# A transformer block on eight cores: FFN products interleaved, V's scratch in whole rows, x loaded by another queue

**Profiler page.** How to read it: one execution, slowest core, us unless ns; L and a number is a source line. 1 busy time by engine, 2 the same in 40 slices (tenths; PEclk the granted TensorE clock), 3 DMA queues, 4 the chain that set the end, 5 groups by cost and what they waited for, 6 DMA issues and landing times.

```text
span 3686.8 us, 45287 instructions; the slowest of 8 cores (3673.9 to 3686.8 us)
## 1 busy us (share of the span) xinstructions
PE 2930.7 (79%) x14338; PEld 1301.9 (35%) x14338; DVE 2464.1 (67%) x4170; ACT 1393.8 (38%) x1794; POOL 314.3 (9%) x878
## 2 busy tenths in 40 slices
PE   0866647676666782999999999999999999999997
PEld 0332223233332340334434433433433433443443
DVE  1444444445554644788888788788788778888876
ACT  0565536666666450322322222222232232232232
POOL 1000000000000000111111111111111111111110
PEclk9978878888788896999999999999999999999999
DMA  9588875887777426344344344344334334434422
GB/s 152 103 170 160 169 135 125 132 155 142 151 132 138 76 47 191 59 83 81 66 84 86 61 86 83 64 82 83 70 77 83 75 72 83 80 67 83 86 58 61
DMA packets 864877, 367.64 MB, mean 100 GB/s; under 512 B 806464, under 2 KB 820800, under 8 KB 863232
## 3 DMA queue, kind: packets, MB, share of 16 engines
q1 hardware_dynamic: 829552, 280.57, 42.1%
q10 hardware_dynamic: 27648, 75.51, 7.7%
q0 software_dynamic: 7440, 8.66, 1.7%
HBM read 196.88 MB, written 75.50 MB: 74 GB/s over the span
## 4 chain that ended last, share of the span: by engine, by line
PE 39%; DVE 26%; issue 11%; DMA 11%; ACT 6%; SPq 5%; POOL 1%; DVEq 1%; ACTq 0%; POOLq 0%
PE pF L475 15%; PE pH L463 13%; PE pj L368 6%; DMA tT<-tn 4%; DVE hb L796 4%; PE pY L449 4%; DMA vscr<-vn 4%; DVE gm L801 4%; ACT gi L595 3%; SPq L198 2%; DVE gq L816 2%; SPq L191 1%; DVE pT L663 1%; PE pj L383 1%; DVE bnz L767 1%
## 5 line engine op out<-in xcount | busy, mean ns | idle before, releaser
L463 PE MATMUL pH<-w,uT 128*128 128x512 fp8e4 x4096 | 939.7, 380 | 178.0 <-DVE hb L796 161.2
L475 PE MATMUL pF<-w,gT 128*128 128x512 fp8e4 x4096 | 896.7, 380 | 5.7 <-DMA gT<-gi 5.7
L590 ACT ACTIVATE hb<-hb 128x512 f32<-128x512 f32 x512 | 321.5, 628 | 1439.1 <-DVE hb L796 1439.1
L368 PE MATMUL pj<-tT,wq 128*128 128x512 bf16 x2048 | 515.5, 412 | 163.3 <-DMA tT<-tn 92.7
L463 PEld LDWEIGHTS pH<-w,uT 128*128 128x128 bf16 x4096 | 384.2, 98 | 723.4 <-issue 301.1
L475 PEld LDWEIGHTS pF<-w,gT 128*128 128x128 bf16 x4096 | 401.2, 98 | 490.9 <-issue 9.2
L796 DVE SCALAR_TENSOR_TENSOR hb<-pH,k,b1b 128x512 f32<-128x512 f32 x512 | 378.4, 739 | 6.9 <-PE pH L463 6.6
L368 PEld LDWEIGHTS pj<-tT,wq 128*128 128x128 bf16 x2048 | 201.7, 104 | 461.9 <-issue 292.8
L801 DVE TENSOR_REDUCE gm<-hb 128x1 f32<-128x512 f32 x512 | 347.4, 678 | 15.0 <-ACT hb L590 15.0
L408 PE MATMUL pO<-pT,vh 128*64 128x128 bf16 x1024 | 59.6, 283 | 284.4 <-DVE oT L673 159.8
L383 PE MATMUL pj<-wq,tT 128*128 128x512 bf16 x1024 | 261.7, 414 | 16.4 <-DVE vn L639 9.6
(11 more groups left out here) (89 smaller groups left out, 2579.8 us busy)
## 6 DMA issues: line engine op xcount, KB each, us to landing
xs<-x SPq DMA_DIRECT2D x128, 256.0 KB
wst<-w1T ACTq DMA_DIRECT2D x64, 512.0 KB
wst<-w2T ACTq DMA_DIRECT2D x64, 512.0 KB
xb<-x SPq DMA_DIRECT2D x128, 256.0 KB, 4.2
out<-fb SPq DMA_DIRECT2D x128, 256.0 KB, 3.4
vscr<-vn SPq DMA_DIRECT2D x128, 128.0 KB, 3.3
vh<-vscr SPq DMA_DIRECT2D x64, 256.0 KB, 4.3
oscr<-oT SPq DMA_DIRECT2D x8, 2048.0 KB, 9.1
```

The source lines that it names most:

```text
L368: ins = t.matmul(pj[:, n % 2, :], wq[:, et, 128 * k:128 * k + 128], tT[st % 2][:, et, :], start=(et == 0), stop=(et == 7))
L463: ins = t.matmul(pH[:, n % 4, :], uT[b % 2][:, et, :], w1[:, et, 512 * ch:512 * ch + 512], start=(et == 0), stop=(et == 7))
L475: ins = t.matmul(pF[:, 512 * half:512 * half + 512], gT[c % 2][:, kt, :], w2[:, kt, 512 * half:512 * half + 512], start=(kt == 0), stop=(k ...
L590: s.activation(hb[:, 512 * c:512 * c + 512], hb[:, 512 * c:512 * c + 512], ACT.Gelu).then_inc(SM["gE"], 1)
```

**Starting point.**

| | before |
|---|---|
| median of 3 runs | 3683.44 us (3678.23 to 3883.12) |
| profiled execution | 3688.38 us, span 3686.8 us on the slowest core |
| busy, whole span | PE 2930.7 us (79%), DVE 2464.1 (67%), ACT 1393.8 (38%), POOL 314.3 (9%) |
| chain that ended last | PE 39%, DVE 26%, issue 11%, DMA 11%, ACT 6%, SP's queue 5% |
| PE busy, 900 to 1100 us (attention) | 138.23 of 200 us, granted clock 0.83 |
| PE busy, 2500 to 3000 us (FFN) | 461.62 of 500 us, granted clock 1.00 |
| DVE busy, the same two stretches | 102.55 of 200 us; 410.30 of 500 us |
| DMA share, the same two stretches | 0.79; 0.40 |

**Task.**

```python
def _L0_attn_ref(x, Wqkv, bqkv, Wo, bo):        # H = 16 heads, D = 64
    b, n, e = x.shape                           # 8, 8192, 1024
    qkv = (x @ Wqkv.T + bqkv).reshape(b, n, 3, h, d).transpose(2, 0, 3, 1, 4)
    q, k, v = qkv[0], qkv[1], qkv[2]
    energy = jnp.einsum('nqhd,nkhd->nhqk', q, k)     # n is the batch of 8: see below
    attention = jax.nn.softmax(energy / jnp.sqrt(jnp.float32(e)), axis=-1)
    out = jnp.einsum('nhql,nlhd->nqhd', attention, v).reshape(b, n, e)
    return out @ Wo.T + bo
def bitlinear(x, w, b):     # act_quant: 8-bit rows by their maximum; weight_quant: -1, 0, 1 times a mean
    return jnp.einsum('bsd,fd->bsf', act_quant(rmsnorm(x)), weight_quant(w)) + b
def _L0_ffn_ref(x, w1, b1, w2, b2):             # 1024 -> 4096 -> 1024
    return bitlinear(jax.nn.gelu(bitlinear(x, w1, b1), approximate=False), w2, b2)

x = x + _layernorm(_L0_attn_ref(_layernorm(x), Wqkv, bqkv, Wo, bo))
x = x + _layernorm(_L0_ffn_ref(_layernorm(x), w1, b1, w2, b2))
```

**Modification.** In the FFN stage TensorE alternates: after each of the eight chunks of the first product it does an eighth of the second product. The second product belongs to a tile one pass older than before (`c = it - 2`), so there is one pass more at the end, the output of a tile comes one pass later, and `zb` has five buffers in place of three (the small tiles are packed to make room). DVE quantizes tile `it - 1` near the start of the next pass. In the attention stage V is written to its scratch as 64 whole rows of 2 KB in each of two DMAs, and regrouped when it is read, by two DMAs in place of one. The loads of x there are issued by POOL, once its own work for the step is done.

```diff
-    vscr = nc.dram_tensor("vscr", [nt, 16, 128, D], BF16, kind="Internal").ap()
+    vscr = nc.dram_tensor("vscr", [nt, 2, 64, E], BF16, kind="Internal").ap()
...
             def write_v(T):
                 sp.wait_ge(SM["vE"], 2 * T + 2)
-                dst = vscr[T].rearrange("g (t h l) d -> (g t) l h d", t=4, l=2)
                 for l in range(2):
-                    sp.dma_start(out=dst[:, l], in_=vn[T % 2][l:128:2, :]
+                    sp.dma_start(out=vscr[T, l], in_=vn[T % 2][l:128:2, :]
                                  ).then_inc(SM["vW%d" % (T % 2)], 16)
...
-                sp.dma_start(out=vh[T % 6][:], in_=vscr[T].rearrange("g q d -> q g d")
-                             ).then_inc(SM["vR%d" % (T % 6)], 16)
+                for l in range(2):
+                    sp.dma_start(out=vh[T % 6][l:128:2], in_=vscr[T, l].rearrange("(g t) (h d) -> (t h) g d", t=4, d=D)
+                                 ).then_inc(SM["vR%d" % (T % 6)], 16)
...
                     for i in range(4):
                         transpose_t(st + 1, i)
-                        if st + 2 < nst:
-                            load_x(st + 2, i)
...
+                if st + 1 < nst:
+                    for i in range(4):
+                        g.wait_ge(SM["tNm"], 4 * st + i + 1)
+                        load_x(st + 1, i)
...
-            for it in range(-1, nt + 2):
-                y, b, c = it + 1, it, it - 1
+            for it in range(-1, nt + 3):
+                y, b, c = it + 1, it, it - 2
...
-                if 0 <= b < nt:
-                    t.wait_ge(SM["uTd%d" % (b % 2)], 16 * (b // 2 + 1))
...
-                    for ch in range(8):
+                for ch in range(8):
+                    if 0 <= b < nt:
...
                         for et in range(8):
                             ins = t.matmul(pH[:, n % 4, :], uT[b % 2][:, et, :],
...
+                    if 0 <= c < nt:
...
+                        for kt in range(4 * ch, 4 * ch + 4):
+                            for half in range(2):
+                                ins = t.matmul(pF[:, 512 * half:512 * half + 512], gT[c % 2][:, kt, :],
...
+            for it in range(-1, nt + 3):
+                a, b, y = it - 3, it, it + 1
                 if 0 <= a < nt:
                     f_evac(a)
                 if y < nt:
                     y_add(y)
+                if 0 <= it - 1 < nt:
+                    g_quant(it - 1)
                 if 0 <= b < nt:
                     h_evac(b, 0)
                 if 0 <= a < nt:
                     out_row(a)
...
                 if y < nt:
                     z_row(y)
+                    z_stats(y)
+                for c in range(1, 8):
+                    if 0 <= b < nt:
+                        h_evac(b, c)
+                        g_max(b, c - 1)
+                    if c == 5 and y < nt:
+                        u_quant(y)
                 if 0 <= b < nt:
...
                     g_max(b, 7)
-                    g_quant(b)
```

More of the change, by code:

```diff
@@ L115, in build_program @@
             yb = tile(bctx, "yb", [128, E])
-            zb = [tile(bctx, "zb%d" % i, [128, E]) for i in range(3)]
+            zb = [tile(bctx, "zb%d" % i, [128, E]) for i in range(5)]
             uq = tile(bctx, "uq", [128, E], F16)
@@ L128, in build_program @@
             gm = tile(bctx, "gm", [128, 8])
[L129 to L151, removed]
+            mvy = [tile(bctx, "mvy%d" % i, [128, 2]) for i in range(2)]
+            mvz = [tile(bctx, "mvz%d" % i, [128, 2]) for i in range(2)]
+            mvf = [tile(bctx, "mvf%d" % i, [128, 2]) for i in range(2)]
+            cy = [tile(bctx, "cy%d" % i, [128, 1]) for i in range(6)]
+            k2 = [tile(bctx, "k2_%d" % i, [128, 1]) for i in range(6)]
+            two = tile(bctx, "two", [128, 14])
+            ry, rz, ra, rf, rg, ssg, k1 = ([two[:, 2 * n + i:2 * n + i + 1] for i in range(2)] for n in range(7))
+            pts = tile(bctx, "pts", [128, 8])
+            pt = [pts[:, i:i + 1] for i in range(8)]
+            sv = tile(bctx, "sv", [128, 10])
+            cf, amx, mcl, rcl, cca, ccb, gmx, gcl, grc, gca = (sv[:, i:i + 1] for i in range(10))
         with ExitStack() as pa:
@@ L186, in sync_prog @@
         def sync_prog(sp):
[L187 to L191, removed]
             def transpose_t(st, i):
@@ L217, in flush_o @@
                 sp.dma_start(out=oscr[blk], in_=oT[:]).then_inc(SM["oF"], 16)
-            for i in range(4):
-                load_x(0, i)
             sp.dma_start(out=bqk[:], in_=dbqk).then_inc(SM["cL"], 16)
@@ L224, in sync_prog @@
                 transpose_t(0, i)
-                load_x(1, i)
             for st in range(nst):
@@ L282, in sync_prog @@
                     load_o(it + 3)
-                a = it - 2
+                q = it - 1
+                if 0 <= q < nt:
+                    sp.wait_ge(SM["gR"], q + 1)
+                    if q >= 2:
+                        sp.wait_ge(SM["fR"], q - 1)
+                    sp.dma_start_transpose(gT[q % 2][:], gi[:]).then_inc(SM["gTd%d" % (q % 2)], 16)
+                a = it - 3
                 if 0 <= a < nt:
@@ L294, in sync_prog @@
                     sp.dma_start_transpose(uT[y % 2][:], ui[:]).then_inc(SM["uTd%d" % (y % 2)], 16)
[L295 to L299, removed]
             sp.wait_ge(SM["oSt0"], 16 * nt)
@@ L305, in pool_prog, with load_x @@
             own.done(g.memset(nhalf[:], -0.5))
+            def load_x(st, i):
+                r0 = 512 * st + 128 * i
+                pair = dx[r0:r0 + 128, :].rearrange("(r c p) e -> p c r e", r=8, c=8)
+                for p in range(2):
+                    g.dma_start(out=xs[i][64 * p:64 * p + 64, :], in_=pair[p]).then_inc(SM["xL%d" % i], 16)
+            for i in range(4):
+                load_x(0, i)
             for c in range(6):
@@ L322, in pool_prog @@
             nh = nhalf[:, 0:1]
-            for it in range(-1, nt + 2):
-                a, b, y = it - 2, it, it + 1
+            for it in range(-1, nt + 3):
+                a, b, y = it - 3, it, it + 1
                 if 0 <= a < nt:
                     g.wait_ge(SM["dF"], a + 1)
-                    own.done(g.tensor_scalar(pt[0][:], mvf[a % 4][:, 1:2], EPS, None, ALU.add))
+                    own.done(g.tensor_scalar(pt[0][:], mvf[a % 2][:, 1:2], EPS, None, ALU.add))
                     own.wait()
-                    g.tensor_tensor(rf[a % 4][:], pt[0][:], nh, ALU.pow).then_inc(SM["pRf"], 1)
+                    g.tensor_tensor(rf[a % 2][:], pt[0][:], nh, ALU.pow).then_inc(SM["pRf"], 1)
                 if y < nt:
                     g.wait_ge(SM["dY"], y + 1)
-                    own.done(g.tensor_scalar(pt[1][:], mvy[y % 4][:, 1:2], EPS, None, ALU.add))
+                    own.done(g.tensor_scalar(pt[1][:], mvy[y % 2][:, 1:2], EPS, None, ALU.add))
                     own.wait()
-                    g.tensor_tensor(ry[y % 4][:], pt[1][:], nh, ALU.pow).then_inc(SM["pRy"], 1)
+                    g.tensor_tensor(ry[y % 2][:], pt[1][:], nh, ALU.pow).then_inc(SM["pRy"], 1)
                     g.wait_ge(SM["dZ"], y + 1)
-                    own.done(g.tensor_scalar(pt[2][:], mvz[y % 4][:, 1:2], EPS, None, ALU.add))
+                    own.done(g.tensor_scalar(pt[2][:], mvz[y % 2][:, 1:2], EPS, None, ALU.add))
                     own.wait()
-                    own.done(g.tensor_tensor(rz[y % 4][:], pt[2][:], nh, ALU.pow))
+                    own.done(g.tensor_tensor(rz[y % 2][:], pt[2][:], nh, ALU.pow))
                     own.wait()
-                    own.done(g.tensor_tensor(pt[3][:], mvz[y % 4][:, 1:2], rz[y % 4][:], ALU.mult))
+                    own.done(g.tensor_tensor(pt[3][:], mvz[y % 2][:, 1:2], rz[y % 2][:], ALU.mult))
                     own.wait()
-                    own.done(g.tensor_tensor(pt[4][:], pt[3][:], rz[y % 4][:], ALU.mult))
+                    own.done(g.tensor_tensor(pt[4][:], pt[3][:], rz[y % 2][:], ALU.mult))
                     own.wait()
@@ L347, in pool_prog @@
                     own.wait()
-                    g.tensor_tensor(ra[y % 4][:], pt[6][:], rz[y % 4][:], ALU.mult).then_inc(SM["pRz"], 1)
+                    g.tensor_tensor(ra[y % 2][:], pt[6][:], rz[y % 2][:], ALU.mult).then_inc(SM["pRz"], 1)
                 if 0 <= b < nt:
                     g.wait_ge(SM["sQ"], b + 1)
-                    own.done(g.tensor_scalar(pt[7][:], ssg[b % 4][:], 1.0 / FF, EPS, ALU.mult, ALU.add))
+                    own.done(g.tensor_scalar(pt[7][:], ssg[b % 2][:], 1.0 / FF, EPS, ALU.mult, ALU.add))
                     own.wait()
-                    g.tensor_tensor(rg[b % 4][:], pt[7][:], nh, ALU.pow).then_inc(SM["pRg"], 1)
+                    g.tensor_tensor(rg[b % 2][:], pt[7][:], nh, ALU.pow).then_inc(SM["pRg"], 1)
         def tensor_prog(t):
@@ L402, in attend @@
                 t.wait_ge(SM["tD"], T + 1)
-                t.wait_ge(SM["vR%d" % (T % 6)], 16 * (T // 6 + 1))
+                t.wait_ge(SM["vR%d" % (T % 6)], 32 * (T // 6 + 1))
```

(67 more changed lines are left out.)

21 lines of the change are left out of this document (removed).

**Estimate beforehand.** FFN bound by TensorE's work plus waits for DVE to empty banks, attention by waits for V: 3683 - 160 (FFN) - 135 (attention) + 10 (start), given as about 3395 us, set to 3385 us, range 3290 to 3480.

**Outcome.** New time over old: 0.941, so faster.

The changed kernel is faster: 0.941 of the time before, interval 0.9375 to 0.9441, which is about 218 of 3683 us. Its profiled execution took 3459.2 us (before: 3688.4), span 3457.6 us. Executions in which one die ran slower, and two such cores in one experiment's FFN stage, are left out, so the plain medians of all runs (3514.1 and 3783.3 us) are not used. 3459 us lies in the forecast range, but the gain is 218 us where 298 were forecast.

The account below looks back on a forecast made before the run.

Parts of the forecast that it names:

- The FFN tile: FFN stage: alternating products end TensorE's wait for DVE, tile from 34.20 to 31.2 to 31.8 us, 155 to 190 us saved.
- The extra pass: End of the FFN stage: one more pass runs one product alone and gives back some 14 us.
- The attention term: Attention stage: less waiting for V's write and read, 9 us for each of 15 steps, 135 us saved.
- The 128-byte pieces: Attention stage: both V waits, 6.6 and 9.0 us a step, stand behind these; 2 KB rows take most away.
- x on POOL's queue: Attention stage: shortens part of DVE's 115.3 us wait for transposes; second step's x behind the weights costs up to 10 us.
- The rival case: Each attention step waits some 15 us for x, DVE keeps the FFN tile at 34.2 us: about 3900 us; slower given 0.02.
- the further 10 us: Last step of the forecast's sum: about 3395 us lowered to 3385 us because the attention gain may be somewhat larger.

**Why the prediction was wrong in size.**

The main cause of the outcome is the FFN stage. It fell from about 2235 to 2038 us because TensorE, alternating the two products, no longer waits for DVE to empty a PSUM bank: a tile takes 31.08 us in place of 34.20, and 64 x 3.12 = 200 us. A kernel with this part alone measured 0.946 of the time before (0.942 to 0.950), 198 of the change's 218 us.

**The FFN tile was forecast rightly, by the right mechanism.** 31.2 to 31.8 us were forecast, from TensorE's own work of about 31.1 and its wait of 2.5 us a tile; 31.08 were measured, with no wait of TensorE for DVE left from 1600 to 3400 us. With the products put back in blocks (all of the first, then all of the second), and the late quantization and DVE's new order kept, a tile took 38.69 us: with the first products back to back the four banks run full, and TensorE stood 1.89 and 3.90 us for DVE. So the gain needs the alternation; without it the same kernel loses 7% (ratio 1.075). Which of the other two parts it needs beside it was not tried. One detail was off: the forecast had the fifth chunk wait for a bank, but before the change five ran through, and the sixth to the eighth waited 0.96, 0.63 and 0.85 us. The Trainium skill (Perfetto Trace Analysis, section Matmuls) advises that independent groups of matmuls rotate through PSUM banks so that emptying one overlaps the next group. The trace agrees, and adds to it: four banks rotated before and after, and the emptying was hidden only once the second product stood between the chunks.

**The extra pass costs nothing, where 14 us were charged.** Outside its 64 tiles the FFN stage holds 2235.9 - 64 x 34.20 = 47 us before and 2037.2 - 64 x 31.08 = 48 us after. By the code, a pipeline that is one pass deeper has one pass more at the end with a second product alone, and one pass more at the start without it. Net of that the FFN gain was 199 us, where 160 were forecast.

**The attention term was mis-sized, and that step failed.** The forecast read 6.6 us a step of DVE's wait for V's write and 9.0 us of TensorE's wait for V's read, counted 9 us of these as saved, and took 15 steps, 135 us. What was wrong is the price: the waits did go, and most of the time did not. In the mean of the eight cores the waits for V fell from 106.7 to 39.6 us over eight steps, 8.4 us a step, while the eight steps went from 650.4 to 638.6 us, 1.5 us a step. The whole attention stage fell by 39 us in the profiled executions (1445.7 to 1406.4), and by 26 us in all executions from the kernel with the FFN part alone. Three measurements show it:

- With V neither written nor read back, the stage still took 1374.2 us. From the kernel with V's old scratch and x on POOL (1426.5 us) that is 52 us, 3.3 us a step, where the waits for V were 49.9 us over half of the steps; from the kernel before, x's move included, it is 71.5 us: even with all of V's traffic gone, little more than half of 135.
- Waits for V can go without the step getting shorter. With x moved to POOL and V's scratch left as it was, they fell from 101.4 to 49.9 us over eight steps, which took 645.4 and 649.6 us. At the same time DVE's wait for the transposes went from 110.0 to 140.4 us, and TensorE's V projection waited 18.1 us for DVE in place of 4.8.
- Waits for V can stay without the step getting longer. With V on POOL's queue and x on SP's, 59.2 us of them were left and the eight steps took 627.1 us; with no V traffic and x on POOL there were none, and they took 627.6.

The step is a chain through several engines, transposes, projection, softmax and the product with V; part of the freed time went to its next link. How much was taken back by transposes that land later once x's loads run beside them stays open: no kernel without V's traffic was run with x on SP.

**The 128-byte pieces were the smaller part of V's waits.** The forecast put both waits down to them. Whole rows alone, with x left on SP, took the waits from 101.4 to 81.5 us over eight steps, and the stage down by 16 to 24 us; moving x alone took them to 49.9. V's write landed in a median of 3.4 to 4.2 us on the eight cores with pieces and of 2.6 to 3.4 with rows; the longest landing lay at 12.8 to 15.1 us with pieces and at 10.8 to 14.2 with rows. SP's queue moved 829,552 packets with pieces and 707,696 with rows: the read still takes pieces. The Trainium skill (Perfetto Trace Analysis, section DMA Optimizations) says that small DMAs below 2 KB have a large overhead per transfer and that larger ones raise throughput. The median landing of the write agrees, shorter by about a quarter; the long landings, one of which stands in the chain right after the next step's transposes, hardly shorten. Issuing V by POOL left them: the longest write there still took 15.4 us on one core. Whether they wait for the transposes inside the DMA engines was not tried and stays open.

**x on POOL's queue gained where a loss was forecast, and not where a gain was.** It was to shorten DVE's wait for the transposes and to cost up to 10 us at the start. The wait for the transposes grew, as told above. x of the second step did queue behind the weights, and DVE waited 36.6 us for it; but the first scores came at 94.9 us in place of 127.3, those of the second step at 194.0 in place of 197.7, those of the third at 270.5 in place of 286.1. In the mean of the cores POOL's inverse root of the eighth step came 12 to 21 us earlier, which is all that x's move is worth (12 to 19 us); the eight steps after it took 4 to 5 us longer, no more than kernels of the same code differ.

**The rival case fell.** It had each step wait 15 us for late loads of x, and a DVE too slow to follow; over the eight steps looked at, no wait of DVE for x appears, and DVE waited 0.26 us a tile for TensorE (14.9 us over 1800 us, 57.9 tiles). So it kept up, but with less to spare than the 1.5 us of the forecast.

**That the time lies in the forecast range is in part luck.** The FFN stage gained 39 us more than forecast, and the attention stage some 100 us less. (The forecast's sum, 3683 - 160 - 135 + 10, makes 3398 and not 3395, and the further 10 us taken off for a larger gain in attention went the wrong way.)

**What to carry to other kernels.**

Where one engine shows a steady wait for another in a stage with few other waits, as TensorE for its banks here, the sum of that wait is a fair price (2.44 us of waits a tile, 3.12 us gained), and the floor (the engine's own work per tile) tells where the gain ends. Where a stage is a chain through several engines and queues, take the whole suspected part out before pricing it: without V's traffic the whole stage got 52 us shorter, about half of what its waits for V added up to (50 us over half of the steps). And take the mean of a wait over all cores before reading it. A deeper software pipeline need not cost its extra pass at the end, if the passes at its start get shorter by as much.

**What the runs showed that was not expected.**

- TensorE was busy without a gap in the FFN stage of the change, 499.16 of 500 us on the slowest core and 998.3 to 1000.0 of 1000 us on all eight, at a granted clock of 1.00, the 2.4 GHz level. With the blocks put back, and waits of 1.89 and 3.90 us in the pass looked at, it was granted 0.93 to 0.94 on average; before the change, with waits of 0.63 to 0.96 us, it was granted 1.00.
- Cores of one execution with the same code reach the FFN stage up to 37 us apart (1400.8 to 1438.0 us with V's old scratch and x on POOL), and then take the same 2038 to 2040 us through it. An effect of 20 us in the attention stage has to be read from the mean of the cores.
- On the cores of one execution, with the same code and stage times within 1% of each other, the waits for V over 650 us lay between 73 and 128 us. The slowest core is not a typical one for its waits.
